# One text tile and six tiles of 122 grid tokens for a patch-embedding, attention and soft-MoE kernel, with another order of VectorE's work

## Chip, cores and metric

The kernel runs on one core of a Trainium2 chip. The metric is the device time of one launch, which handles the whole batch of 32 images, in microseconds (us).

## The reference

For each of 32 images a convolution of 16x16 patches with stride 8 gives 27x27 = 729 grid tokens of width 192; a class token stands before them and 77 text tokens behind, 807 in all. One transformer block follows:

```python
h = concat([cls, conv(x)]) + pos ; h = concat([h, txt])        # 807 x 192
q, k, v = layernorm(h) @ qkv_w.T + qkv_b                       # 12 heads of 16
h = h + softmax(q k^T / 4) v @ proj_w.T + proj_b
xn = l2_normalize(layernorm(h))
logits = xn @ l2_normalize(slots)                              # 8 experts x 4 slots
h = h + softmax(logits, slots) @ expert_mlp(softmax(logits, tokens)^T @ xn)
```

The published reference also has the l2 norm of the slots times a scale, exact GELU in the experts and a bias in each of their layers. All of it is in fp32.

## The kernel before

**Tiles.** The 807 tokens of an image stand in `NT = 7` tiles on the partitions. A tile holds four rows of the grid (`TG = 108` tokens) and seven text tokens (`TX = 7`), 115 in all (`TS`); the last holds 81 grid tokens, the class token and 35 text tokens, 117 in all (`TL`). So there are seven convolution tiles, and each is six matrix products in the program (lines 391 to 397), 12 matmul instructions in fp32.

**Software pipeline.** `images` (line 219) runs `step(i)` on every engine. In step `i` the attention of image `i` goes through `UNITS = 21` units: three groups of four heads (`g = u // 7`), and seven key tiles in each (`u % 7`). The rest of the work is filled into the units: the preparation of image `i + 1` or `i + 2` (convolution `conv`, transposes of the normalised tokens `xnT`, `qk`, `v`) through the PSUM bank `ps_a`, and what follows the attention for image `i - 1` (`proj`, transposes `x2T`, logits `lg`, `tok`, `xtT`, `xt`, `hidden`, `cT`, `yt`, `y`) through the PSUM bank `ps_c`. The table `FILLS` (line 192) says which fills stand in which unit; two more are in `WITH_PV` (line 199). Each bank holds one fill: TensorE may begin the next fill of a bank only when VectorE or ScalarE has read the one before out (semaphores `a_drained`, `c_drained`).

**TensorE** in a unit (line 563): scores of the next unit, first pair (line 502, four matmuls); `weigh`, probabilities times v into `ps_o` (line 518); a `WITH_PV` fill, if there is one; scores, second pair; then the fills of the unit in their order.

**ScalarE** in a unit (line 634): four exponentials of the next unit (line 601), the first part of each `qk` fill (line 618), the copy of each `x2T` fill (line 628), the exponential of the slot weights (line 648), and in some units half of a `guess` (lines 608 and 611): 1/den as exp(-ln den) over 128x808, which table `GUESS` (line 631) places.

**VectorE** in a unit (line 988): the `WITH_PV` fill; in units 6, 13 and 20 `collect`, which copies `ps_o` out (lines 832 to 849); the drains of the unit's fills; `factor2` and `normalise` (lines 794 to 811) in the units of `NORM1` and `NORM2`; the statistics (`stats1`, `stats2`, `combine`); `divide` in the units of `DIVIDE` (lines 851 to 870: one Newton step, and oT times it, each operation over 128x808); and `gelu` parts 1 and 2, a chain of some 18 small operations, in the unit behind `hidden`.

**GpSimd** raises variances to the power -0.5 for both layer norms (lines 1040 to 1053). **SyncE's queue** issues the DMAs: it loads `x` and text, writes `parts` (q and k in pieces) to a scratch in DRAM and loads them back in another layout, and stores `y`. Each engine's queue is served in program order.

Behind the main loop stands a second pass over all images that runs only if a bound on the logits is passed; it does not run on these inputs.

The lines on which the order of VectorE's work rests:

```python
NORM1 = (AT["conv", 3] + 1, AT["conv", 6] + 1)
NORM2 = (AT["proj", 1] + 1, AT["proj", 3] + 1)
WEIGHTS, GELU = AT["xtT", 0], AT["hidden", 0] + 1
DIVIDE = {11: (0, 0, 1), 12: (0, 2), 19: (1, 0, 1, 2), 1: (2, 0, 1), 2: (2, 2, 3)}
```

Of the kernel before, what the change touches and what calls it, by code (L numbers as in the profile page):

```python
# [21 lines left out]
GR = 4  # L22
TG = GR * G
TGL = G * G - (NT - 1) * TG
TX = 7
TS = TG + TX
TL = N - (NT - 1) * TS
NP = N + 1
HF = NP // 2
# [18 lines left out]
    x_loaded=48, txt_loaded=32, a_filled=21, a_drained=21, stats_done=7, a_chain=2,  # L48
# [5 lines left out]
    max_ready=1, weights_exp=1, hidden_ready=1, out_written=80,  # L54
# [10 lines left out]
def early_fusion(nc, B, t, scr_parts, scr_shift, out):  # L65

    with ExitStack() as ctx:
# [26 lines left out]
        pos = sb("pos_sb", [TG, NT, D])  # L94
# [46 lines left out]
        oT = sb("oT", [128, NG, NP])  # L141
# [9 lines left out]
        lgT = sb("lgT", [4 * NS, 2 * TS + 2])  # L151
# [34 lines left out]

        def rows(tile):
            return TL if tile == NT - 1 else TS
# [5 lines left out]
            (("proj", 2), ("conv half", 5), ("proj", 3)), (("conv", 5), ("x2T", 0)), (("x2T", 1), ("conv", 6)),  # L194
# [35 lines left out]
        def _(sp):  # L230
            def load_x(a):

                sp.wait_ge(sem["a_filled"], upto("a_filled", a - 1, a_nth["conv", NT - 1]))
# [13 lines left out]
            load(tokb[:], t["tok_b"].partition_broadcast(TG))  # L247
# [880 lines left out]
```

## Time and profile before

| | |
|---|---|
| median of 3 runs | 3593.68 us (3586.16 to 3598.04) |
| profiled execution | 3590.42 us, its span 3588.6 us |
| TensorE busy | 3287.6 us, 92% of the span |
| ScalarE busy | 2427.6 us, 68% |
| VectorE busy | 1753.7 us, 49% |
| mean granted clock of TensorE | 0.964 |

The span is from the first to the last instruction that the profiler saw; the execution's own time is 1.8 us longer. TensorE's busy time is of pipelined matmuls with modelled ends. The granted clock is in parts of full speed, which is 2.4 GHz; 0.50 is 1.2 GHz. One step of the pipeline (21 units, one image) takes some 106 to 109 us in the middle of the run.

### The profile page before, as it was taken

Reading aid. Unit: us, or ns where it says so; the run is one execution under the profiler, and the core shown is the slowest. Engines: PE = TensorE matmul, PEld = TensorE weight load, DVE = VectorE, ACT = ScalarE, POOL = GpSimd, SP = SyncE. Lnnn points to the kernel's source line nnn. Section 1 sums busy time; section 2 is a strip of 40 time slices with the busy share of each in tenths; the row PEclk is TensorE's granted clock in tenths of the full one; section 3 lists DMA queues with packets and bytes.
Section 4 is the critical chain, followed back from the end, with each engine's and each line's share of the span. In section 5 each row is a group of like instructions: output and inputs, shape, how many; then the busy total and the mean of one; then the engine's idle time right before and its main releaser. Section 6 shows DMA issues by size and latency. Waiting matters only on the chain.

```text
span 3588.6 us, 61573 instructions
## 1 busy us (share of the span) xinstructions
PE 3287.6 (92%) x24456; PEld 1781.2 (50%) x24456; DVE 1753.7 (49%) x5418; ACT 2427.6 (68%) x3233; POOL 233.2 (6%) x325
## 2 busy tenths in 40 slices
PE   4999999999999999999999999999999999999985
PEld 3455555555545455545555545555455455545533
DVE  3244555554545544555554545544545454555534
ACT  0676677676677776676776777776676776676772
POOL 0000000000000000000000000000000000000000
PEclk7999999999999999999999999999999999999996
DMA  2333243333233223233333233323243333243220
GB/s 73 85 74 80 64 91 78 70 64 86 67 91 79 70 62 90 64 91 77 70 71 83 64 91 81 70 69 81 63 91 80 69 68 83 64 91 77 56 49 15
DMA packets 115390, 264.04 MB, mean 74 GB/s; under 512 B 24235, under 2 KB 53305, under 8 KB 115093
## 3 DMA queue, kind: packets, MB, share of 16 engines
q1 hardware_dynamic: 115092, 260.01, 31.9%
q8 instruction: 195, 3.19, 0.4%
q14 instruction: 103, 0.84, 0.1%
HBM read 160.60 MB, written 99.26 MB: 72 GB/s over the span
## 4 chain that ended last, share of the span: by engine, by line
PE 73%; DVE 15%; issue 5%; ACT 5%; DMA 0%; DVEq 0%; POOL 0%; SPq 0%; POOLq 0%; ACTq 0%
PE ps_o L518 21%; PE ps_s L502 16%; PE ps_a L414 8%; PE ps_c L433 5%; PE ps_a L391 4%; PE ps_a L421 4%; PE ps_a L397 3%; ACT probs L601 3%; PE ps_c L486 3%; PE ps_a L393 2%; PE ps_a L395 2%; PE ps_c L440 1%; DVE den L849 1%; PE ps_a L407 1%; DVE den L859 1%
## 5 line engine op out<-in xcount | busy, mean ns | idle before, releaser
L601 ACT ACTIVATE probs<-ps_s 115x808 f32<-115x808 f32 (+1 forms) x2688 | 2111.9, 841 | 731.1 <-PE ps_s L502 730.4
L518 PE MATMUL ps_o<-probs,v 115*17 115x404 f32 (+1 forms) x10752 | 1075.5, 515 | 3.2 <-ACT probs L601 1.5
L502 PE MATMUL ps_s<-Qs,Ks 48*115 48x404 f32 (+1 forms) x5376 | 873.8, 398 | 49.0 <-ACT probs L601 48.8
L502 PEld LDWEIGHTS ps_s<-Qs,Ks 48*115 48x115 f32 (+1 forms) x5376 | 392.4, 177 | 706.9 <-ACT probs L601 516.2
L518 PEld LDWEIGHTS ps_o<-probs,v 115*17 115x17 f32 (+1 forms) x10752 | 243.5, 97 | 515.6 <-issue 470.0
L414 PE MATMUL ps_a<-xnT,w_qk_sb 96*128 96x404 f32 x768 | 321.6, 543 | 5.8 <-DVE parts L734 4.1
L722 DVE TENSOR_TENSOR h<-ps_a,pos_sb 108x192 f32<-108x192 f32 (+1 forms) x224 | 78.5, 350 | 502.0 <-PE ps_a L397 493.8
L618 ACT ACTIVATE parts<-ps_a,b_qk_sb 128x404 fp32r<-128x404 f32 x192 | 114.7, 597 | 276.6 <-PE ps_a L414 275.1
L734 DVE SCALAR_TENSOR_TENSOR parts<-ps_a,b_qk_sb,parts 128x404 fp32r<-128x404 f32 x192 | 122.6, 639 | 316.7 <-ACT parts L618 316.7
L391 PE MATMUL ps_a<-w_conv_sb,xa_sb 128*108 128x192 f32 (+1 forms) x896 | 198.7, 345 | 35.7 <-DVE h L722 24.5
L433 PE MATMUL ps_c<-w_p_sb,oT 128*117 128x192 f32 x896 | 179.7, 342 | 51.6 <-DVE oT L870 49.0
L1040 POOL TENSOR_TENSOR ve<-mv,const 117x4 f32<-117x4 f32 x64 | 32.4, 507 | 2554.0 <-DVE mv L791 2554.0
L886 DVE TENSOR_TENSOR h<-ps_c,h 117x384 f32<-117x384 f32 (+1 forms) x128 | 65.0, 508 | 262.7 <-PE ps_c L433 262.7
L433 PEld LDWEIGHTS ps_c<-w_p_sb,oT 128*117 128x117 f32 x896 | 145.5, 185 | 81.4 <-issue 76.9
L414 PEld LDWEIGHTS ps_a<-xnT,w_qk_sb 96*128 96x128 f32 x768 | 139.6, 198 | 90.1 <-issue 31.8
L397 PE MATMUL ps_a<-w_conv_sb,xa_sb 128*108 128x192 f32 (+1 forms) x896 | 183.7, 328 | 0.0
L925 DVE SCALAR_TENSOR_TENSOR y<-ps_c,crec,h 117x192 f32<-117x192 f32 x224 | 84.3, 412 | 203.3 <-PE ps_c L486 203.3
L421 PE MATMUL ps_a<-w_v_sb,xnT 96*117 96x192 f32 (+1 forms) x896 | 179.2, 339 | 3.9 <-DVE parts L734 2.8
L391 PEld LDWEIGHTS ps_a<-w_conv_sb,xa_sb 128*108 128x108 f32 (+1 forms) x896 | 134.0, 171 | 78.0 <-issue 38.2
L745 DVE COPY v<-ps_a 117x384 f32<-117x384 f32 (+1 forms) x128 | 64.8, 506 | 203.8 <-PE ps_a L421 203.8
L421 PEld LDWEIGHTS ps_a<-w_v_sb,xnT 96*117 96x117 f32 (+1 forms) x896 | 145.8, 184 | 30.5 <-issue 23.5
L397 PEld LDWEIGHTS ps_a<-w_conv_sb,xa_sb 128*108 128x108 f32 (+1 forms) x896 | 147.5, 171 | 1.7
(135 smaller groups left out, 3070.7 us busy)
## 6 DMA issues: line engine op xcount, KB each, us to landing
scr_parts<-parts SPq DMA_DIRECT2D x96, 808.0 KB, 3.3
Qs<-scr_parts SPq DMA_DIRECT2D x576, 101.0 KB, 3.7
Ks<-scr_parts SPq DMA_DIRECT2D x576, 101.0 KB, 5.0
xa_sb<-in_x SPq DMA_DIRECT2D x32, 756.0 KB, 4.6
out<-y SPq DMA_DIRECT2D x32, 486.0 KB
xb_sb<-in_x SPq DMA_DIRECT2D x64, 189.0 KB, 5.2
out<-y SPq DMA_DIRECT2D x32, 60.8 KB
h<-in_txt SPq DMA_DIRECT2D x32, 31.5 KB
```

The lines of the kernel that those rows point to most:

```text
L391: mm(o, xa[:, 0, G * (r0 + dr):G * (r0 + dr + g)], w_conv[:, 2 * dr], start=(dr == 0), stop=False)
L397: last = mm(o, xa[:, 1, G * (r0 + dr):G * (r0 + dr + g)], w_conv[:, 2 * dr + 1], start=False, stop=(dr == 1))
L414: last = mm(bank[:, 0:HF], w_qk[:, kk, 128 * c:128 * c + 128], xnT[0:96, kk, hf * HF:hf * HF + HF], start=(kk == 0), stop=(kk == 1))
L421: last = mm(bank[0:TL, n * D:n * D + D], xnT[0:kp, kk, TS * tile:TS * tile + TL], w_v[0:kp, kk], start=(kk == 0), stop=(kk == 1), skip_gro ...
L433: last = mm(bank[0:TL, n * D:n * D + D], oT[:, slab, TS * tile:TS * tile + TL], w_p[:, slab], start=(slab == 0), stop=(slab == 1), skip_gr ...
L486: last = mm(bank[0:TL, n * D:n * D + D], cT[:, tile % 2], yt[:, tile // 2], start=True, stop=True, skip_group_check=True)
L502: last = mm(ps_s[0:m, hf, r, 0:HF], Ks[64 * r:64 * r + kr, buf, pair, TS * tile:TS * tile + m], Qs[64 * r:64 * r + kr, buf, pair, hf * HF: ...
L518: last = mm(ps_o[32 * j:32 * j + HD + 1, hf, 0:HF], v[0:m, b % 2, tile, 4 * g + j], probs[0:m, (b + unit) % 2, j, hf * HF:hf * HF + HF], s ...
L601: nc.scalar.activation(probs[0:m, (b + unit) % 2, 2 * pair:2 * pair + 2, hf * HF:hf * HF + HF], ps_s[0:m, hf, :, 0:HF], ACT.Exp).then_inc( ...
L618: nc.scalar.activation(parts[:, (a + c) % 2, 0, hf * HF:hf * HF + HF], ps_a[:, 0:HF], ACT.Identity, bias=b_qk[:, c:c + 1])\
L734: V.scalar_tensor_tensor(parts[:, buf, 1, cols], ps_a[:, 0:HF], b_qk[:, c:c + 1], parts[:, buf, 0, cols], ALU.add, ALU.subtract)\
L925: last = V.scalar_tensor_tensor(y[:, tile], ps_c[0:TL, n * D:n * D + D], crec[:, column(tile):column(tile) + 1], h2[:, tile], ALU.mult, AL ...
```

## The change

Tile `t` now begins at grid token `122 t`: six tiles hold the 729 grid tokens (five of 122 and one of 119), and the seventh holds the 77 text tokens and the class token, 78 rows. `first(tile)` gives the first token of a tile. There are six convolution tiles, and the text is one DMA instead of two, the output four instead of five. The matmuls of `v` and `proj` read 122 columns from `first(tile)` for every tile; `xnT` and `oT` are made wider (851 columns) for that.

The fills stand in other units. VectorE copies `x2T` out, where ScalarE did. In each unit of VectorE, `divide`, `gelu` parts 1 and 2, `factor2` with `normalise` for the second layer norm, and the second half of the first layer norm now come first, ahead of `collect` and of the drains; `divide` is in one piece per group, in units 9, 19 and 2. `guess` moves: its two halves are in units 7 and 8, 16 and 18, 0 and 1.

```diff
-GR = 4
-TG = GR * G
-TGL = G * G - (NT - 1) * TG
-TX = 7
-TS = TG + TX
-TL = N - (NT - 1) * TS
+NC = NT - 1
+TS = 122
+TL = TS
...
+WIDE = G * G + TL
...
-    x_loaded=48, txt_loaded=32, a_filled=21, a_drained=21, stats_done=7, a_chain=2,
+    x_loaded=48, txt_loaded=16, a_filled=20, a_drained=20, stats_done=7, a_chain=2,
...
+        def first(tile):
+
+            return N if tile == NT else min(TS * tile, G * G)
+
         def rows(tile):
-            return TL if tile == NT - 1 else TS
+            return first(tile + 1) - first(tile)
...
-            (("proj", 2), ("conv half", 5), ("proj", 3)), (("conv", 5), ("x2T", 0)), (("x2T", 1), ("conv", 6)),
-            (("v", 0), ("x2T", 2)), (("v", 1), ("x2T", 3)), (("xnT", 2), ("tok", 0), ("xnT", 3)), (("qk", 0),),
-            (("v", 2),), (("qk", 1), ("xt", 0)), (("hidden", 0), ("qk", 2)), (("cT", 0), ("qk", 3)),
-            (("yt", 0), ("qk", 4)), (("y", 0), ("v", 3), ("y", 1)), (("y", 2), ("qk", 5), ("y", 3)),
-            (("conv", 0),), (("conv", 1),))
+            (("proj", 2), ("conv half", 5), ("proj", 3)), (("conv", 5), ("x2T", 0)), (("v", 0), ("x2T", 1)),
+            (("v", 1), ("x2T", 2)), (("xnT", 2), ("x2T", 3), ("xnT", 3)), (("qk", 0), ("tok", 0)), (("qk", 1),),
+            (("v", 2),), (("qk", 2), ("xt", 0)), (("hidden", 0), ("qk", 3)), (("cT", 0), ("qk", 4)),
+            (("qk", 5), ("yt", 0)), (("y", 0), ("v", 3)), (("y", 1), ("conv half", 0)), (("y", 2), ("conv", 0)),
+            (("y", 3), ("conv", 1)))
         WITH_PV = {10: ("lg", 0), 13: ("xtT", 0)}
-        A_FROM, C_FROM = 19, 3
+        A_FROM, C_FROM = 18, 3
...
             def load_txt(a):
+                if a >= 1:
+
+                    sp.wait_ge(sem["stats_done"], upto("stats_done", a - 1, NT))
...
-            GUESS = ((7, 10), (17, 18), (20, 0))
-            GUESSED = lambda i, u: i if u >= NT - 1 else i - 1
+            GUESS = ((7, 8), (16, 18), (0, 1))
+            GUESSED = lambda i, u: i if u >= NT else i - 1
...
-            NORM1 = (AT["conv", 3] + 1, AT["conv", 6] + 1)
-            NORM2 = (AT["proj", 1] + 1, AT["proj", 3] + 1)
+            NORM1 = (AT["conv", 3] + 1, AT["conv", NC - 1] + 1)
+            NORM2 = (AT["proj", 1] + 1, AT["proj", 3] + 2)
             WEIGHTS, GELU = AT["xtT", 0], AT["hidden", 0] + 1
-            DIVIDE = {11: (0, 0, 1), 12: (0, 2), 19: (1, 0, 1, 2), 1: (2, 0, 1), 2: (2, 2, 3)}
+            DIVIDE = {2: NG - 1, 9: 0, 19: 1}
...
+                    if u in DIVIDE and live(i if u >= NT else i - 1):
+                        for part in range(4 if DIVIDE[u] == NG - 1 else 3):
+                            divide(i if u >= NT else i - 1, DIVIDE[u], part)
+                    if u == GELU and live(i - 1):
+                        gelu(i - 1, 1)
+                        gelu(i - 1, 2)
+                    for part in range(2):
+                        if u == NORM2[part] and live(i - 1):
+                            factor2(i - 1, part)
+                            normalise(x2[:, :, 0:D], h2, mv2, sc2[:, 1], part, "x2_ready")
+                    if u == NORM1[1] and live(i + 1):
+                        norm1(i + 1, 1)
                     if u in WITH_PV and live(c_image(i, u)):
                         finish(c_image(i, u), WITH_PV[u])
```

Three places show what this does to VectorE's queue in the middle of the run.

VectorE before, from the end of the GELU chain to the drain of `yt` and of `qk` 4 (units 15 and 16; `pd`, `pn` are the two polynomials, `hm` the masked hidden layer, `yt` the experts' output):

```order
L950 SCALAR_TENSOR_TENSOR pd<-pd,u 96x64
L952 TENSOR_SCALAR pd<-pd 96x64
L953 RECIPROCAL pd<-pd 96x64
L954 TENSOR_TENSOR pn<-pn,pd 96x64
L955 SCALAR_TENSOR_TENSOR pn<-pn,u 96x64
L957 SCALAR_TENSOR_TENSOR hm<-pn,mask_sb 96x128 x2
L918 TENSOR_TENSOR yt<-ps_c,b_up_sb 32x192 x4
```

The same place now, with the drains of `cT`, `qk` 4 and `qk` 5 behind the chain:

```order
L951 SCALAR_TENSOR_TENSOR pd<-pd,u 96x64
L953 TENSOR_SCALAR pd<-pd 96x64
L954 RECIPROCAL pd<-pd 96x64
L955 TENSOR_TENSOR pn<-pn,pd 96x64
L956 SCALAR_TENSOR_TENSOR pn<-pn,u 96x64
L958 SCALAR_TENSOR_TENSOR hm<-pn,mask_sb 96x128 x2
L905 COPY cT<-ps_c 128x244
L726 SCALAR_TENSOR_TENSOR parts<-ps_a,b_qk_sb,parts 128x404
L730 TENSOR_REDUCE top<-parts 128x1
L726 SCALAR_TENSOR_TENSOR parts<-ps_a,b_qk_sb,parts 128x404
L730 TENSOR_REDUCE top<-parts 128x1
L919 TENSOR_TENSOR yt<-ps_c,b_up_sb 32x192 x4
```

The chain moved from the end of unit 15 to its head, and `yt` from the first fill of unit 16 to the second.

VectorE before, in unit 5 (`h` out of `ps_c` is the drain of a `proj` fill, `sc` the factor of the second layer norm, `x` its result):

```order
L886 TENSOR_TENSOR h<-ps_c,h 117x384
L886 TENSOR_TENSOR h<-ps_c,h 117x192
L798 TENSOR_TENSOR sc<-pow 117x4
L801 TENSOR_SCALAR sc<-sc 117x4
L803 RECIPROCAL sc<-sc 117x4
L805 TENSOR_TENSOR sc<-sc,pow 117x4
L811 TENSOR_SCALAR x<-h,mv,sc 117x192 x4
```

And now:

```order
L790 TENSOR_TENSOR sc<-pow 122x4
L793 TENSOR_SCALAR sc<-sc 122x4
L795 RECIPROCAL sc<-sc 122x4
L797 TENSOR_TENSOR sc<-sc,pow 122x4
L803 TENSOR_SCALAR x<-h,mv,sc 122x192 x4
L882 TENSOR_TENSOR h<-ps_c,h 122x384
L882 TENSOR_TENSOR h<-ps_c,h 122x192
```

The drains of `proj` 2 and `proj` 3 now stand behind the normalisation, and that behind GpSimd's power.

VectorE now, in unit 9 (`den` and `oT` are the division of group 0, in units 11 and 12 before; the copies are the drains of `xnT` 2, `x2T` 3 and `xnT` 3):

```order
L848 TENSOR_TENSOR den<-den,rec 128x808
L851 SCALAR_TENSOR_TENSOR den<-den,rec 128x808
L856 SCALAR_TENSOR_TENSOR oT<-oT,den 128x808
L720 COPY xnT<-ps_a 96x319
L887 COPY x2T<-ps_c 96x319
L720 COPY xnT<-ps_a 96x319
```

Three operations over 128x808 now stand ahead of the first drain of that unit.

## Rows read from the trace of the kernel before

**Rows 1.** The chain of work that ended last, by engine (page).

```profile
PE 73%; DVE 15%; issue 5%; ACT 5%; DMA 0%; DVEq 0%; POOL 0%; SPq 0%; POOLq 0%; ACTq 0%
```

**Rows 2.** Waits in total over the run: who waited for whom, us, times, longest.

```profile
PE ps_c L482 <- DVE hm L957: 82.9, 32, 3.9
PE ps_c L433 <- DVE oT L870: 49.0, 31, 7.7
PE ps_s L502 <- ACT probs L601: 48.8, 122, 0.9
PE ps_c L453 <- DVE max_diag L894: 31.9, 32, 1.9
```

**Rows 3.** Timeline: start us, us; convolution on TensorE, tiles of 81 and 108.

```profile
1744.76 0.49 PE L393 MATMUL ps_a<-w_conv_sb,xb_sb 128*81 128x192 f32 x2
1745.08 0.49 PE L395 MATMUL ps_a<-w_conv_sb,xb_sb 128*81 128x192 f32 x2
...
1804.81 0.49 PE L393 MATMUL ps_a<-w_conv_sb,xb_sb 128*108 128x192 f32 x2
1805.13 0.49 PE L395 MATMUL ps_a<-w_conv_sb,xb_sb 128*108 128x192 f32 x2
```

**Rows 4.** Groups by line and form: weight loads of the convolution, busy us, mean ns.

```profile
L397 PEld LDWEIGHTS ps_a<-w_conv_sb,xa_sb 128*108 128x108 f32 x768 | 128.2, 175 | 0.2
...
L397 PEld LDWEIGHTS ps_a<-w_conv_sb,xa_sb 128*81 128x81 f32 x128 | 19.3, 151 | 1.5
```

**Rows 5.** Stretches: us, busy of PE, PEld, DVE, ACT, POOL, PEclk, DMA share, GB/s.

```profile
1614.40:1723.50 109.10, 102.65 (x764) 55.47 (x764) 54.14 (x169) 75.90 (x102) 7.32 (x10) 0.97 0.34 75
1723.50:1829.40 105.90, 99.54 (x764) 54.42 (x764) 54.10 (x168) 75.74 (x102) 7.32 (x10) 1.00 0.34 77
...
1682.00:1686.50 4.50, 4.50 (x25) 1.41 (x24) 1.12 (x2) 2.18 (x3) 0.00 (x0) 0.50 1.06 139
```

**Rows 6.** Timeline of oT up to 3500 us: last division of each image, first and last start.

```profile
L870 DVE TENSOR_TENSOR oT<-oT x31: 999/1000/1002, 213.9 to 3431.6; 128x808 f32<-128x808 f32 x31
```

**Rows 7.** Timeline: the GELU chain's start, and the waits at yt and at proj.

```profile
1785.05 0.18 DVE L944 TENSOR_SCALAR pd<-u 96x64 f32<-96x64 f32 x1
...
1788.56 0.89 PE L482 MATMUL ps_c<-w_up_sb,hm 96*128 96x192 f32 x4 [2.62 <-DVE hm L957]
...
1830.60 1.53 PE L433 MATMUL ps_c<-w_p_sb,oT 128*117 128x192 f32 x8 [1.37 <-DVE oT L870]
```

**Rows 8.** Timeline: the guess in unit 20 and the scores that follow.

```profile
1812.23 0.88 ACT L608 ACTIVATE rec<-den 128x808 f32<-128x808 f32 x1 [1.93 <-DVE den L849]
...
1813.89 0.44 PE L502 MATMUL ps_s<-Qs,Ks 48*115 48x404 f32 x2 [0.77 <-ACT probs L601]
```

**Rows 9.** Timeline of unit 5: power on GpSimd, drain, proj 3, factor, normalise.

```profile
1733.23 1.64 POOL L1053 TENSOR_TENSOR pow<-ve,const 117x8 f32<-117x8 f32 x1
...
1735.16 0.56 DVE L886 TENSOR_TENSOR h<-ps_c,h 117x384 f32<-117x384 f32 x1 [2.44 <-PE ps_c L433]
...
1735.93 0.81 PE L433 MATMUL ps_c<-w_p_sb,oT 128*117 128x192 f32 x4
...
1737.06 0.15 DVE L798 TENSOR_TENSOR sc<-pow 117x4 f32<-117x4 f32 x1
...
1737.86 1.25 DVE L811 TENSOR_SCALAR x<-h,mv,sc 117x192 f32<-117x192 f32 x4
```

**Rows 10.** Timeline: three transposes, a unit's first scores, its first fill; one division.

```profile
1760.26 0.46 PE L407 MATMUL ps_a<-ident_sb,xn 115*96 115x115 f32 x3
1760.65 0.62 PE L502 MATMUL ps_s<-Qs,Ks 48*115 48x404 f32 x4
...
1763.24 1.62 PE L414 MATMUL ps_a<-xnT,w_qk_sb 96*128 96x404 f32 x4
...
1766.57 0.99 DVE L856 TENSOR_TENSOR den<-den,rec 128x808 f32<-128x808 f32 x1
```

**Rows 11.** Groups by line and form: VectorE's copies of xnT out of PSUM.

```profile
L728 DVE COPY xnT<-ps_a 96x460 f32<-96x460 f32 x64 | 39.9, 624 | 5.8 <-PE ps_a L407 5.8
...
L728 DVE COPY xnT<-ps_a 96x347 f32<-96x347 f32 x64 | 32.7, 511 | 5.2 <-PE ps_a L407 4.3
```

More of the change, by code:

```diff
@@ L405, in prepare @@
                     hf, tiles = quads[k]
-                    for n, tile in enumerate(tiles):
-                        last = nc.tensor.transpose(bank[0:96, n * TS:n * TS + rows(tile)],
+                    for tile in tiles:
+                        c0 = first(tile) - first(tiles[0])
+                        last = nc.tensor.transpose(bank[0:96, c0:c0 + rows(tile)],
                                                    xn[0:rows(tile), tile, 96 * hf:96 * hf + 96],
@@ L420, in prepare @@
                             kp = 96 + kk
-                            last = mm(bank[0:TL, n * D:n * D + D], xnT[0:kp, kk, TS * tile:TS * tile + TL],
+                            last = mm(bank[0:TL, n * D:n * D + D], xnT[0:kp, kk, first(tile):first(tile) + TL],
                                       w_v[0:kp, kk], start=(kk == 0), stop=(kk == 1), skip_group_check=True)
@@ L432, in finish @@
                         for slab in range(2):
-                            last = mm(bank[0:TL, n * D:n * D + D], oT[:, slab, TS * tile:TS * tile + TL],
+                            last = mm(bank[0:TL, n * D:n * D + D], oT[:, slab, first(tile):first(tile) + TL],
                                       w_p[:, slab], start=(slab == 0), stop=(slab == 1), skip_group_check=True)
@@ L438, in finish @@
                     hf, tiles = quads[k]
-                    for n, tile in enumerate(tiles):
-                        last = nc.tensor.transpose(bank[0:96, n * TS:n * TS + rows(tile)],
+                    for tile in tiles:
+                        c0 = first(tile) - first(tiles[0])
+                        last = nc.tensor.transpose(bank[0:96, c0:c0 + rows(tile)],
                                                    x2[0:rows(tile), tile, 96 * hf:96 * hf + 96],
@@ L445, in finish @@
                         for q in range(4):
-                            n = 2 * TS if q < 3 else TL
-                            last = mm(bank[NS * q:NS * q + NS, 0:n], slots[:, kk], x2T[:, kk, 2 * TS * q:2 * TS * q + n],
+                            c0, n = first(2 * q), 2 * TS if q < 3 else rows(NC)
+                            last = mm(bank[NS * q:NS * q + NS, 0:n], slots[:, kk], x2T[:, kk, c0:c0 + n],
                                       start=(kk == 0), stop=(kk == 1), tile_position=(0, NS * q))
@@ L501, in scores @@
                     for r in range(2):
[L502 removed]
+                        last = mm(ps_s[0:m, hf, r, 0:HF], Ks[64 * r:64 * r + kr, buf, pair, first(tile):first(tile) + m],
                                   Qs[64 * r:64 * r + kr, buf, pair, hf * HF:hf * HF + HF], start=True, stop=True,
@@ L546, in maxima @@
                     pe.wait_ge(sem["m_drained"], upto_shifted("m_drained", a, 84))
-                    for q, tile in enumerate(tiles):
-                        last = nc.tensor.transpose(ps_s[0:NH, 0, n, q * TS:q * TS + rows(tile)],
+                    for tile in tiles:
+                        c0 = first(tile) - first(tiles[0])
+                        last = nc.tensor.transpose(ps_s[0:NH, 0, n, c0:c0 + rows(tile)],
                                                    mx[0:rows(tile), tile], ident[0:rows(tile), 0:rows(tile)])
@@ L725, in prepare @@
                     hf, tiles = quads[k]
-                    c0 = TS * tiles[0]
-                    c1 = TS * tiles[-1] + rows(tiles[-1])
+                    c0 = first(tiles[0])
+                    c1 = first(tiles[-1] + 1)
                     V.tensor_copy(xnT[0:96, hf, c0:c1], ps_a[0:96, 0:c1 - c0]).then_inc(sem["a_drained"], 1)
@@ L1000, in step @@
                             prepare(a_image(i, u), fill)
[L1001 removed]
+                        elif fill[0] not in PREPARES and live(c_image(i, u)):
                             finish(c_image(i, u), fill)
[L1003 to L1009 removed]
+                            if fill[0] == "hidden":
+                                gelu(c_image(i, u), 0)
                     for fill in FILLS[u]:
                         after_fill(i, u, fill)
+                    if u == NORM1[0] and live(i + 1):
+                        norm1(i + 1, 0)
                     if u == C_FROM - 1:
```

130 lines of the change are left out of this document (54 added, 76 removed).

## The prediction

> **What bounds the kernel now.** I began with the chain that ended last [rows 1]: TensorE holds 73% of it, VectorE 15%, ScalarE 5%. TensorE is the bound, and at places it stands still for VectorE, though that engine is idle half of the time. So the next view was the waits in total [rows 2]. Four of them matter: the experts' second matmul waits for the GELU chain (`hm`, 83 us), the first `proj` for the last division (`oT`, 49), the scores for ScalarE's exponentials (49), and `tok` for `max_diag` (32). The timeline of one image shows each as a gap in TensorE's row: 2.62 us at `yt` and 1.37 at `proj` [rows 7], 0.77 at the scores of unit 0 [rows 8]. The stretches [rows 5] show a further cost. Two neighbouring images take 109.1 and 105.9 us with the same work; in the longer one the granted clock is 0.97, and in the 4.5 us from 1682.0 it is 0.50, which is 1.2 GHz. That fall comes right behind a wait for `hm`. The image with clock 1.00 has a gap of 2.62 us too, so such a gap is followed by a fall only sometimes; no fall follows the 1.37 us at `proj` in these images. Over 30 periods the mean is (3431.6 - 213.9) / 30 = 107.26 us [rows 6].
>
> **The tiles.** One of seven convolution tiles goes, with its 12 matmul instructions, a drain and its place between two units. Two instructions take 0.32 us from start to start [rows 3], so the tile takes 12 x 0.16 = 1.95 us, about 2.0 with its switch from the neighbours, and all of it is on TensorE's path: 32 x 2.0 = 64 us. The tiles that stay get wider. From 81 to 108 columns the spacing stays 0.32 us [rows 3], so I take 122 at the same. The load itself does grow, 151 to 175 ns, 0.9 ns a column [rows 4]; it lies beside the matmuls. The scores, exponentials and `weigh` keep their number (seven key tiles) and their free sizes. The 78-row text tile is no cheaper, since the time goes by the free size, and no dearer. Transposes stream the same 807 tokens in all.
>
> The Trainium skill (TensorE: Matmul & The Clock Gate, Part 3) says that a weight load overlaps running matmuls only when it goes to other rows of the array; the convolution's loads use all 128 rows, so by that rule each wider load would be paid in full. The trace disagrees: 27 columns more moved the spacing by nothing. The rule's result is a rival below.
>
> **The DMAs** are one text load and one store fewer per image, of the same bytes. `load_txt` gets a wait for the statistics of the image before (ready early in unit 7). Behind it on SyncE's queue stands `write_parts`, whose data come with `qk` 1 in unit 11, so it hides. The `qk` fills end in unit 16 instead of 18, and the reloads have more room.
>
> **The order on VectorE.** A unit begins on TensorE with scores, `weigh` and scores; its first fill starts 2.59 us after its start [rows 10]. Work at the head of VectorE's unit is thus free up to about 2.6 us, and beyond if the first fill's drain is not needed at once.
> - GELU, units 14 to 16: the chain runs some 3.4 us (from 1785.05 to just before `yt` at 1788.56 [rows 7]). It now starts at the head of unit 15 and is followed by the drains of `cT` and of two `qk`; `yt` is the second fill of unit 16. I count it ready about a us into unit 16, four ahead of need. The 83 us go. `yt`'s own drain ends only about 0.2 us before `y` 0 wants it; that is the thinnest cover here.
> - `oT`: the guess halves go to units 0 and 1, the four operations to the head of unit 2. They end before unit 3's first fill by some 2 us. 49.0 less the 7.7 of the run's last image [rows 2], where nothing covers it: 41 us go.
> - `tok` now has a `qk` fill (1.6 us [rows 10]) between `lg` and itself, more than the 0.95 or so a time that the 32 us are: all go.
> - ScalarE sat 1.93 us before the guess in unit 20, waiting for `collect`, and the scores then waited 0.77 [rows 8] and twice a little more. With the guess in units 0 and 1 `den` is long there. Of the 49 us I take 37 (1.2 an image); the rest lies at the run's ends.
> - `x2T`'s copies move from ScalarE to VectorE, about 2.2 us an image (twice some 0.62, twice some 0.5 [rows 11]). VectorE has 54 of 106 us busy [rows 5] and no `x2T` is needed at once. Cost nothing, but for unit 9 below.
>
> **What is late next.** Two heads are not covered.
> - Unit 5: `factor2` and `normalise` now stand ahead of the drain of `proj` 2, and `proj` 3 needs that drain. GpSimd's power ends at 1734.87; then 0.8 us of small operations (1737.06 to 1737.86), 1.2 of `normalise`, 0.56 of the drain: 1737.55. `proj` 3 starts at 1735.93 now [rows 9]. New wait: 1.6 us.
> - Unit 9: the division starts about 0.6 us into the unit, behind the drain of `x2T` 2 and the guess's second half, takes 3 x 1.03, and the copy of `xnT` 2 another 0.51 [rows 10, 11]: ready at 4.25. `xnT` 3 would start at 2.6 + 2 x 0.39 = 3.4 (three transposes take 0.39 [rows 10]). New wait: 0.85 us.
> Together 2.45 us an image, 31 times: 76 us.
>
> **The clock.** 107.26 - 105.9 = 1.36 us an image [rows 5, 6], 41 us. With the 2.62 us gap gone the longest regular one is 1.6, nearer to the 1.37 that no fall follows; I take the 41 us as gained.
>
> **The sum.** The profiled execution took 3590.4 us, 3.3 below the median of the runs. 3590 - 64 (tile) - 83 - 41 - 32 - 37 (waits) - 41 (clock) + 76 (new waits) = **3368 us**.
>
> **The rivals.**
> - *The clock still falls.* The wait in unit 5 is longer than the harmless 1.37 us, and the wait at `proj` is the only row for a gap of that size. If every second image still loses 3.2 us: 3368 + 41 = 3409.
> - *A third wait.* The drains are queued behind long heads at five places, and the cover of `y` 0 is 0.2 us. One to two us an image more: 3399 to 3430. Against it: elsewhere I find a us or more of room.
> - *Wide weights show.* At 0.9 ns a column [rows 4] the removed tile saves 81 x 12 x 0.9 = 0.9 us less, since the convolution's total of 729 columns stays, and `v`, `proj` and `y` with 70 loads of 5 more columns lose 0.3: 1.2 x 32 = 38 us, 3406. Its evidence is the page's rule; the spacing of [rows 3] speaks against it.
> - *The heads are harmless.* If TensorE's queue hides units 5 and 9: 3368 - 76 = 3292. Against it: one bank holds one fill, and VectorE's queue is in order.
> - *The waits only move.* The gaps reappear at the same size elsewhere, and only the tile is gained: 3526.
> - *Slower.* The heads start late. Each head waits for another engine (the guess stands behind four exponentials on ScalarE, the power is GpSimd's), and every drain and `collect` queue behind it. The heads together are some 18 us an image. If two thirds of that reach TensorE, 12 us, the time is 3292 + 12 x 31 = 3664. It turns to a loss above (3590 - 3292) / 31 = 9.6 us; I find 2.45.
>
> **How the numbers follow.** The forecast 3368 has 0.55 (its own range 3345 to 3390); the clock 0.12; a third wait 0.12; wide weights 0.05; harmless heads 0.08; waits that only move 0.03; slower 0.03; no change within 0.3%, which is about what a measurement of this kernel can tell, 0.02. The range 3320 to 3415 leaves out the harmless heads, the last three and about half of the third wait, some 0.2. Faster 0.95, same 0.02, slower 0.03.
>
> **What would show it.** Right: 24 conv instructions fewer in two images; periods near 100 us; no wait for `hm` or `max_diag`; `proj` waiting for `oT` only at the run's end; new waits of `proj` for a drain (about 50 us in all) and of the `xnT` transposes for one (about 26); a granted clock near 1.00 from 200 to 3200 us. Wrong: a clock of 0.5 in the middle, conv matmuls spaced over 0.17 us, or a wait at `yt`, `y` or `weigh` of over half a us an image.

## The result, and the profile after

The changed kernel takes 3419.86 us (median of 4 runs, 3415.27 to 3429.05) against 3589.99 (4 runs, 3586.16 to 3598.04): ratio 0.9524, 95% interval 0.9501 to 0.9546. It is faster, as forecast, but 52 us above the 3368 of the forecast and 5 above the end of its range. The profiled execution took 3429.05 us.

The page of the changed kernel: its span, the busy time of TensorE and VectorE, and the chain that ended last, by engine.

```profile
span 3427.2 us, 60675 instructions
...
PE 3230.8 (94%) x24072; PEld 1758.7 (51%) x24072; DVE 1816.9 (53%) x5515; ACT 2381.2 (69%) x3105; POOL 234.0 (7%) x325
...
PE 85%; DVE 9%; POOL 2%; issue 1%; ACT 1%; DMA 0%; SPq 0%; POOLq 0%; ACTq 0%; DVEq 0%
```

The chain is TensorE's for 85% instead of 73% [rows 1]. TensorE's waits in the changed kernel (us in total, times, longest):

```profile
PE ps_c L433 <- DVE h L882: 51.5, 34, 4.2
PE ps_a L392 <- DVE h L714: 34.2, 4, 32.8
PE ps_a L407 <- DVE xnT L720: 27.6, 33, 1.2
PE ps_s L502 <- ACT probs L602: 10.0, 29, 0.8
...
PE ps_c L433 <- DVE oT L862: 7.2, 1, 7.2
...
PE ps_c L454 <- DVE max_diag L895: 3.2, 2, 1.9
```

Against [rows 2]: the wait for `hm` is gone, `oT` is left with 7.2 us in one image, ScalarE with 10.0 of 48.8, `max_diag` with 3.2 of 31.9. The first and third rows are new: the drain of `proj` 2 in unit 5 and the copy of `xnT` 2 in unit 9. The second row is the setup.

The timeline of one image in the changed kernel shows both heads, the wider convolution, and the store at the end:

```profile
1258.33 1.64 POOL L1057 TENSOR_TENSOR pow<-ve,const 122x8 f32<-122x8 f32 x1
...
1260.00 0.16 DVE L790 TENSOR_TENSOR sc<-pow 122x4 f32<-122x4 f32 x1 [2.17 <-POOL pow L1057]
...
1260.82 1.25 DVE L803 TENSOR_SCALAR x<-h,mv,sc 122x192 f32<-122x192 f32 x4
1261.98 0.55 DVE L882 TENSOR_TENSOR h<-ps_c,h 122x384 f32<-122x384 f32 x1
...
1262.58 0.91 PE L433 MATMUL ps_c<-w_p_sb,oT 128*122 128x192 f32 x4 [1.46 <-DVE h L882]
...
1263.98 2.67 PE L518 MATMUL ps_o<-probs,v 78*17 78x404 f32 x16
...
1283.90 0.48 PE L407 MATMUL ps_a<-ident_sb,xn 122*96 122x122 f32 x3 [0.84 <-DVE xnT L720]
...
1338.58 0.49 PE L393 MATMUL ps_a<-w_conv_sb,xb_sb 128*122 128x192 f32 x2
1338.90 0.49 PE L395 MATMUL ps_a<-w_conv_sb,xb_sb 128*122 128x192 f32 x2
...
3410.38 0.42 DVE L926 SCALAR_TENSOR_TENSOR y<-ps_c,crec,h 122x192 f32<-122x192 f32 x1 [1.09 <-PE ps_c L486]
3410.82 8.72 SPq L316 DMA_DIRECT2D out<-y  x4
```

GpSimd's power ends at 1259.97, then come the factor (four small operations), `normalise` and the drain, and `proj` 3 stood still for 1.46 us. Convolution at 122 columns is spaced 0.32 us, as at 81 and 108 [rows 3]. And right behind the 1.46 us wait `weigh` takes 2.67 us for 16 matmuls, where 1.55 is usual: the clock has fallen.

Stretches of the changed kernel, with the columns of [rows 5]:

```profile
2578.10:2677.30 99.20, 96.91 (x754) 52.93 (x753) 55.86 (x171) 74.43 (x97) 7.34 (x10) 1.00 0.38 82
...
1262.50:1265.50 3.00, 2.92 (x20) 1.41 (x24) 1.62 (x10) 1.58 (x2) 0.34 (x2) 0.80 0.00 0
1265.50:1268.50 3.00, 3.00 (x15) 1.45 (x8) 2.10 (x7) 1.18 (x2) 1.32 (x1) 0.50 0.00 0
...
10.00:15.00 5.00, 2.26 (x9) 1.96 (x8) 3.82 (x5) 0.00 (x0) 0.00 (x0) 1.00 0.13 52
15.00:20.00 5.00, 0.00 (x0) 0.00 (x0) 3.95 (x11) 0.00 (x0) 0.00 (x0) 0.50 0.13 51
...
600.00:1200.00 600.00, 586.28 (x4411) 321.17 (x4410) 327.17 (x992) 435.02 (x567) 44.05 (x60) 0.97 0.35 79
```

Last divisions of the changed kernel, in two stretches of the run (count, first and last start):

```profile
L862 DVE TENSOR_TENSOR oT<-oT x15: 999/1001/1001, 1041.8 to 2475.7; 128x808 f32<-128x808 f32 x15
...
L862 DVE TENSOR_TENSOR oT<-oT x7: 1001/1001/1001, 2578.1 to 3173.3; 128x808 f32<-128x808 f32 x7
```

There are two kinds of image. From 2578.1 on a period is (3173.3 - 2578.1) / 6 = 99.2 us at a clock of 1.00. Up to 2475.7 it is (2475.7 - 1041.8) / 14 = 102.42, and each holds a fall of the clock. A fall thus costs 3.2 us. I count one as a stretch of 5 us with a granted clock under 0.95; between 200 us and the last image the changed kernel has 23, from 240 to 2490 in every image, and none behind, though the wait in unit 5 goes on at 1.44 to 1.47 us up to 3189. The kernel before has 18 behind its 30 waits of 2.62 us, the last at 3295, also in a pattern: every second image from 820 to 2110, every image from 2430 to 2970. Most of what the forecast lost, it lost on the clock.

A clean image set against the clean one of [rows 5], 105.9 to 99.2, is 6.7 us shorter: TensorE's busy time is 2.6 us less (99.54 to 96.91) and its idle time 4.1 less (6.36 to 2.29).

### The profile page after: what moved, and what is told of

Same layout as the page of the kernel before. It is cut to its first block, busy times and chain, and to the rows that moved or that the text cites. A ratio compares the mean times of both kernels' runs of the same rounds, so it can differ in the third digit from the quotient of the medians.

```text
span 3427.2 us, 60675 instructions
## 1 busy us (share of the span) xinstructions
PE 3230.8 (94%) x24072; PEld 1758.7 (51%) x24072; DVE 1816.9 (53%) x5515; ACT 2381.2 (69%) x3105; POOL 234.0 (7%) x325
## 4 chain that ended last, share of the span: by engine, by line
PE 85%; DVE 9%; POOL 2%; issue 1%; ACT 1%; DMA 0%; SPq 0%; POOLq 0%; ACTq 0%; DVEq 0%
PE ps_o L518 27%; PE ps_s L502 20%; PE ps_a L414 9%; PE ps_a L421 5%; PE ps_a L397 4%; PE ps_a L392 4%; PE ps_c L433 4%; PE ps_c L486 3%; PE ps_a L395 2%; PE ps_a L393 2%; POOL pow L1057 2%; DVE x L803 1%; PE ps_c L441 1%; DVE den L851 1%; DVE h L882 1%
## 5 line engine op out<-in xcount | busy, mean ns | idle before, releaser
L602 ACT ACTIVATE probs<-ps_s 122x808 f32<-122x808 f32 (+2 forms) x2688 | 2117.4, 840 | 817.0 <-PE ps_s L502 810.7
L518 PE MATMUL ps_o<-probs,v 122*17 122x404 f32 (+2 forms) x10752 | 1072.5, 518 | 0.4 <-ACT probs L602 0.4
L502 PE MATMUL ps_s<-Qs,Ks 48*122 48x404 f32 (+2 forms) x5376 | 867.8, 399 | 10.4 <-ACT probs L602 10.0
L502 PEld LDWEIGHTS ps_s<-Qs,Ks 48*122 48x122 f32 (+2 forms) x5376 | 393.7, 178 | 642.1 <-ACT probs L602 461.1
L518 PEld LDWEIGHTS ps_o<-probs,v 122*17 122x17 f32 (+2 forms) x10752 | 250.4, 98 | 494.2 <-issue 493.5
L433 PE MATMUL ps_c<-w_p_sb,oT 128*122 128x192 f32 x896 | 181.7, 343 | 58.7 <-DVE h L882 51.5
L392 PE MATMUL ps_a<-w_conv_sb,xa_sb 128*122 128x192 f32 (+1 forms) x768 | 170.1, 345 | 44.0 <-DVE h L714 34.2
L421 PE MATMUL ps_a<-w_v_sb,xnT 96*122 96x192 f32 (+1 forms) x896 | 179.0, 339 | 5.3 <-DVE parts L726 2.7
L397 PE MATMUL ps_a<-w_conv_sb,xa_sb 128*122 128x192 f32 (+1 forms) x768 | 174.1, 354 | 0.0
L392 PEld LDWEIGHTS ps_a<-w_conv_sb,xa_sb 128*122 128x122 f32 (+1 forms) x768 | 125.4, 187 | 72.9 <-DVE h L714 35.6
L421 PEld LDWEIGHTS ps_a<-w_v_sb,xnT 96*122 96x122 f32 (+1 forms) x896 | 144.9, 186 | 31.3 <-issue 23.0
L397 PEld LDWEIGHTS ps_a<-w_conv_sb,xa_sb 128*122 128x122 f32 (+1 forms) x768 | 145.7, 205 | 0.0
```

Source lines behind the costliest of these rows:

```text
L392: mm(o, xa[:, 0, at(dr)], w_conv[:, 2 * dr], start=(dr == 0), stop=False)
L397: last = mm(o, xa[:, 1, at(dr)], w_conv[:, 2 * dr + 1], start=False, stop=(dr == 1))
L421: last = mm(bank[0:TL, n * D:n * D + D], xnT[0:kp, kk, first(tile):first(tile) + TL], w_v[0:kp, kk], start=(kk == 0), stop=(kk == 1), skip ...
L433: last = mm(bank[0:TL, n * D:n * D + D], oT[:, slab, first(tile):first(tile) + TL], w_p[:, slab], start=(slab == 0), stop=(slab == 1), ski ...
L502: last = mm(ps_s[0:m, hf, r, 0:HF], Ks[64 * r:64 * r + kr, buf, pair, first(tile):first(tile) + m], Qs[64 * r:64 * r + kr, buf, pair, hf * ...
L518: last = mm(ps_o[32 * j:32 * j + HD + 1, hf, 0:HF], v[0:m, b % 2, tile, 4 * g + j], probs[0:m, (b + unit) % 2, j, hf * HF:hf * HF + HF], s ...
```

## The experiments

Times are medians. Kernels measured together share their runs of the kernel before, and the ratio is to those: e1 to e4 on one chip, e5 and e7 to e9 on a second, e6 and e10 on a third, e11 and e12 on a fourth, e13 and e14 on a fifth. The changed kernel was not run again beside them. The kernel before took 3590 to 3600 us in these groups, so a difference across groups is uncertain by some 10 us. Falls are counted in the profiled execution alone. Seven of the kernels below add work that no output uses (e7, e8, e10, e11) or compute convolution products more than once (e9, e13, e14); none leaves anything out.

**e1: is it the unit 5 wait that the clock falls behind?** Theory A: yes, and the fall goes with it. Theory B: the falls come from something else, and only the wait goes. The changed kernel with `norm2` part 0 moved behind the drain of `proj` 2:

```diff
-                        if u == NORM2[part] and live(i - 1):
-                            factor2(i - 1, part)
+                    if u == NORM2[1] and live(i - 1):
+                        norm2(i - 1, 1)
...
+                            if fill == ("proj", 2):
+                                norm2(c_image(i, u), 0)
```

> The changed kernel, but the first factor and normalisation of the second layer norm stand behind the drain of proj 2 in unit 5 instead of ahead of it. Theory A: the clock falls because of the wait of proj 3 for that drain (1.46 us an image). Then the wait goes (51 us over the run shrink to under 8, at the run's end), the granted clock stays at 1.00 in the middle, periods are near 97.5 us instead of 102.4, and the time is 3420 - 46 (waits) - 79 (22 falls of 3.6 us) = 3295. Rival B: the falls come from the pattern of work as such, or attach to the next wait (0.84 us in unit 9). Then the waits go but the falls stay: about 3374.

3301.33 us, ratio 0.9184 [0.9143, 0.9224]. There is no fall in the whole main loop. In e1's waits the drain is left with 2.6 us at the run's end, and the row of `xnT` is as it was; behind it stands e1's main loop as one stretch, with the clock at 1.00:

```profile
PE ps_a L407 <- DVE xnT L720: 27.7, 33, 1.2
```

```profile
220.00:3130.00 2910.00, 2884.46 (x22448) 1579.64 (x22442) 1658.32 (x5111) 2222.15 (x2897) 220.07 (x300) 1.00 0.37 83
```

118 us for a wait of 51: the other 67 are for the most part the clock, as 23 falls of 3.2 us are 74. A holds.

**e2: the division too.** e1 with `DIVIDE = {2: NG - 1, 12: 0, 19: 1}` (unit 12 instead of 9).

> The same, and the division of group 0 moves from unit 9 to the head of unit 12, so that xnT 3 need not wait. Theory A: 26 us less than the kernel with the first edit alone, 3269, no regular wait of TensorE over 0.3 us, clock 1.00. Rival B: falls stay, about 3348. Rival C: unit 9 has too little TensorE work (3.8 us) and ScalarE bounds it, so little of the 26 us comes back: within 8 us of the first edit alone.

3280.28 us, 0.9130 [0.9090, 0.9170]; the wait for `xnT` fell from 27.7 to 10.9, no falls. 16.8 us less of waiting gave 21, not the 26 expected: 0.30 us an image of that wait stay. This wait costs about what its row says, and brings no falls with it.

**e3: the tiles alone.** New tiles and DMAs, but fills, division and GELU in the old order, and the copies of `x2T` on ScalarE (`copy_x2T`).

```diff
-            DIVIDE = {2: NG - 1, 9: 0, 19: 1}
+            DIVIDE = {11: (0, 0, 1), 12: (0, 2), 19: (1, 0, 1, 2), 1: (2, 0, 1), 2: (2, 2, 3)}
...
-            GUESS = ((7, 8), (16, 18), (0, 1))
+            GUESS = ((7, 10), (17, 18), (20, 0))
...
+            def copy_x2T(c, k):
```

> The new tiles with the order of work of the kernel before (fills, divisions, GELU, guess, x2T on ScalarE), only the seventh convolution taken out of unit 7. Theory A: the convolution tile is 2.0 us of TensorE, but unit 7 is left with one short fill and ScalarE's exponentials bound it at about 4.0 us, so 1.3 us an image are gained: about 3590 - 43 = 3547, with the waits for hm, oT, max_diag as before. Rival: all 2.0 us count, 3526. Rival W (wide weight loads cost): 3564 or more.

3602.98 us, 1.0011 [0.9987, 1.0036]: nothing gained, a clear miss. e3's waits, its timeline where fills got short, and one of its clean images:

```profile
PE ps_s L502 <- ACT probs L602: 73.0, 209, 0.8
```

```profile
1853.98 0.45 PE L502 MATMUL ps_s<-Qs,Ks 48*122 48x404 f32 x2 [0.20 <-ACT probs L602]
1854.72 0.45 PE L502 MATMUL ps_s<-Qs,Ks 48*122 48x404 f32 x2 [0.29 <-ACT probs L602]
```

```profile
604.70:710.20 105.50, 98.33 (x754) 52.99 (x754) 53.74 (x167) 75.54 (x102) 7.33 (x10) 1.00 0.34 77
```

Scores now wait for ScalarE 209 times, 73.0 us, instead of 122 times and 48.8 [rows 2]. A clean period is 105.5 us against 105.9 [rows 5]: TensorE's busy time falls by 1.2 us instead of the tile's 2, and its idle time grows by 0.8. So I take it that with a tile's 2 us off TensorE, ScalarE's exponentials, guess and `x2T` copies bound those units; no run changes ScalarE's work in this order. And the first images begin 13 us later (first last-division at 226.7 us, 213.9 in [rows 6]), which takes back what the loop gains.

**e9: what a tile costs in the new order.** e2, with all six products of convolution tile 4 computed twice.

> The kernel with both edits, with the six matrix products of convolution tile 4 done twice (12 more matmul instructions an image, the same result). Theory A: in the new order a convolution tile is 2.0 us on TensorE's path: 3280 + 32 x 2.0 = 3344. Rival: as in the old order, where the missing tile gave back 0.4 us an image, other engines bound the units: within 15 us of 3280.

3343.53 us, 0.9304: 63.3 us over e2 (62.6 by the ratios), 1.98 an image, and no falls. In the new order the tile lies wholly on the path. So the saved 64 us are real there, and not in e3's.

**e6: the `x2T` copies.** e2 with these copies back on ScalarE.

```diff
-                        elif fill[0] not in PREPARES and live(c_image(i, u)):
+                        elif fill[0] not in PREPARES and fill[0] != "x2T" and live(c_image(i, u)):
...
+                nc.scalar.activation(x2T[:, hf, c0:c1], ps_c[0:96, 0:c1 - c0], ACT.Identity)\
+                    .then_inc(sem["c_drained"], 1)
```

> The kernel with both edits (norm behind the drain, division in unit 12), with the copies of x2T back on ScalarE. Theory: neither engine is late for them, so 3280 within 10 us. Rival S: as in the old order with the new tiles, ScalarE has the guess and two x2T copies in units 7 and 8 and holds back the scores: 0.5 to 1.5 us an image, 3295 to 3325, with a wait of the scores for the exponentials above 25 us in all.

3325.5 us, 0.9237: 45 us slower than e2 (38 by the ratios), against an expected 10 at most and at the rival's upper end. Its waits for exponentials, and one image of e2 and one of e6:

```profile
PE ps_s L502 <- ACT probs L602: 26.4, 87, 0.8
```

```profile
608.30:705.30 97.00, 96.70 (x755) 53.06 (x754) 55.50 (x172) 74.43 (x97) 7.35 (x10) 1.00 0.37 84
```

```profile
613.70:712.00 98.30, 97.32 (x754) 53.21 (x753) 53.74 (x168) 75.77 (x101) 7.36 (x10) 1.00 0.36 83
```

The waits are 16 us more than e2's 10.6 (30 times). The period is 98.3 us against 97.0, and half of that is TensorE's busy time with the same matmuls, 97.32 against 96.70: most of it is in the scores, whose 3840 matmuls over 122 columns take 634.0 us instead of 615.1. That is some 39 us in the loop; e6's last two images are 8 us longer than e2's. The move was not neutral; it gains.

**e4: the kernel before with the GELU early.** Parts 1 and 2 of `gelu` go to the head of unit 15, nothing else.

```diff
+                    if u == GELU and live(i - 1): 
+                        gelu(i - 1, 1)
+                        gelu(i - 1, 2)
```

> The kernel before with one edit: parts 1 and 2 of the GELU stand at the head of VectorE's unit 15. Theory A: the wait for hm (83 us) goes and the falls of the clock that followed it go too (about 41 us): 3590 - 83 - 41 = 3466, clock near 1.00. Rival B: the falls attach to the 1.37 us wait at proj or another: 3507 or above.

3458.51 us, 0.9615 [0.9573, 0.9656]. All falls vanish, though the 1.37 us at `proj` stay in each image (`oT` 49.0 us, 31 times). Three moved lines earn 141 of the 170 us: 83 of wait, the rest for the most part clock.

**e5: the edges.** e2, with `pos` and `tok_b` padded to 128 partitions, and the store of the grid cut in two.

```diff
-        pos = sb("pos_sb", [TS, NC, D])
+        pos = sb("pos_sb", [128, NC, D])
...
-                put(dst[1:1 + first(NC - 1)].rearrange("(t p) d -> p t d", p=TS), y[0:TS, 0:NC - 1])
+                grid = dst[1:1 + first(NC - 1)].rearrange("(t p) d -> p t d", p=TS)
+                put(grid[0:112], y[0:112, 0:NC - 1])
+                put(grid[112:TS], y[112:TS, 0:NC - 1])
```

> The kernel with both edits (norm behind the drain, division in unit 12), with the position table padded to 128 partitions and loaded over all of them, and the big output store cut into 112 and 10 rows. Theory D: transfers over 122 partitions run on few of the 16 DMA engines (share 0.13, about 50 GB/s from 10 to 20 us, and again in the last 12 us), which puts 10 us on the setup and some 6 on the tail. Then VectorE's add of pos starts near 21 us instead of 31, the last division of image 0 near 211 us instead of 220, and the time is 3280 - 16 = 3264. Rival: the setup is bound by something else (the number of loads), no change.

3267.58 us, 0.9088 [0.9064, 0.9112], the fastest of all. Its stretches at the start:

```profile
5.00:10.00 5.00, 1.43 (x5) 1.43 (x5) 4.20 (x8) 0.00 (x0) 0.00 (x0) 1.00 1.05 315
10.00:15.00 5.00, 2.77 (x9) 2.25 (x8) 3.82 (x5) 0.00 (x0) 0.00 (x0) 1.00 0.69 188
```

From 10 us on its 16 DMA engines are 0.69 busy at 188 GB/s; in the changed kernel they are 0.13 busy at 52, with some 10 us more until the same setup operation starts (30.98 against 20.14). A share of 0.13 is that of two engines out of 16, an estimate. The end, from the last `y` drained to the last instruction, is 9.6 us instead of 16.4. I changed both at once, so which pieces each needs is not separated.

**e7 and e8: the wait made by hand.** e2 with a memset on VectorE ahead of the drain of `proj` 2, 1616 columns (e7) or 2600 (e8):

```diff
+        idle = sb("idle", [NH, 2600])
...
+                    if k == 2:
+                        V.memset(idle[:], 0.0)
```

> The kernel with both edits, plus one memset of 12x1616 on VectorE ahead of the drain of proj 2, which leaves TensorE a wait of about 1.0 us in unit 5. It adds work of no use. Theory A (the size of the wait decides on the fall of the clock, and 0.84 and 1.37 us were harmless elsewhere): 3280 + 31 x 1.0 = 3311, clock 1.00. Rival P (the place decides: a wait in unit 5 is followed by falls whatever its size): 3311 + 79 = 3390.

> The same with a memset of 12x2600: a wait of about 1.8 us in unit 5. Theory A: longer than the 1.46 us of the changed kernel, so falls in most images: 3280 + 31 x 1.8 = 3336, and 22 to 31 falls of 3.5 us: 3413 to 3445. Rival: falls only now and then, under 10: below 3371.

e7: 3339.67 us, 0.9289, 1 fall. e8: 3457.51 us, 0.9624, 25 falls. Both waits came out longer than the 1.0 and 1.8 us meant, and both times lie above theory A's. The wait rows of e7 and of e8:

```profile
PE ps_c L434 <- DVE h L889: 44.5, 34, 2.3
```

```profile
PE ps_c L434 <- DVE h L889: 77.3, 34, 3.3
```

An image waits 1.29 us in e7 and 2.31 in e8. So 1.29 is nearly harmless in these runs and 2.31 is not. e8's falls leave out every fifth image (754, 1266, 1778, 2290, 2802 us).

**e10 and e11: as long a wait elsewhere.** e2 with reductions on VectorE ahead of the last addition of `oT`, so that the first `proj` waits in unit 3: 1.43 us in e10, and 2.28 in e11, whose slabs are (6, 6, 6, 2).

```diff
+                    for n, slabs in enumerate((6, 6, 4)):
+                        V.tensor_reduce(idle[:, n:n + 1], w_conv[:, 0:slabs], axis=AX.XY, op=ALU.max)
```

> The kernel with both edits, plus three reductions of no use ahead of the last addition into oT in unit 2, which leave TensorE a wait of about 1.5 us at proj 0 in unit 3, and perhaps 0.4 at xnT 0 behind it. Theory A (the size decides): falls of the clock as with the 1.46 us in unit 5 of the changed kernel, in most images: 3280 + 31 x 1.9 + 60 to 90 = 3400 to 3430. Rival P (the place decides, unit 3 is harmless): 3339, clock 1.00.

> The 1.43 us wait of the first proj in unit 3, which cost no fall of the clock, is lengthened by 0.9 us to about 2.3 us, the size that gave 25 falls in unit 5. Base: 3348 us + 31 x 0.9 = 3376 us. If the place protects (what TensorE does around unit 3): no or few falls, 3370 to 3385 us. If the size decides and 1.43 was just under it: 18 to 27 falls in the middle of 29 images at about 3.7 us each, 3440 to 3480 us.

e10: 3348.05 us, 0.9305, no fall, where theory A had falls in most images; its wait is 0.03 us shorter than the changed kernel's. e11: 3388.64 us, 0.9420 [0.9390, 0.9449], between the two expectations, with 11 falls. After the first image they come at 330, 630, 930 and so on to 3030, in every third image and in no other. Two neighbouring images of e11, each just behind its 2.3 us wait:

```profile
531.00:534.00 3.00, 2.75 (x26) 1.23 (x28) 1.76 (x5) 1.58 (x2) 0.00 (x0) 1.00 0.00 0
631.00:634.00 3.00, 3.00 (x21) 1.45 (x24) 1.75 (x4) 1.36 (x2) 0.00 (x0) 0.56 0.00 0
```

The place protects nothing, and the size decides nothing alone: the same wait is followed by a fall in one image and not in the next two.

**e12: same wait, other period.** The changed kernel with only its division moved to unit 12, as in e2.

> The changed kernel with only its division moved from unit 9 to unit 12; the wait of about 1.46 us for the drain in unit 5 stays in every image, the period gets some 0.55 us shorter. If the size of the unit 5 wait alone decides: 20 or more falls in the middle of 30 images, 3420 - 17 = 3395 to 3405 us. If the falls hang on something beside it (the length of the period, the second wait in unit 9 4 units later), their number changes clearly: under 12 falls, 3340 to 3375 us.

3356.25 us, 0.9327 [0.9301, 0.9354]: 64 us faster for 17 us of wait. The drain's wait is all there:

```profile
PE ps_c L433 <- DVE h L882: 51.8, 34, 4.2
```

But only 5 falls follow it in the middle of the run (530, 1520, 1625, 2515, 2615). Its clean period is 98.7 us, 0.5 shorter.

**e13 and e14: only the moment.** Both keep the changed kernel's waits and add products of convolution tile 4, which leave no gap: three in every image (e13, shown), or six in image 12 alone (e14).

```diff
+                    for _ in range(3 if kind == "conv" and k == 4 else 0):
+                        mm(o, xa[:, 0, at(0)], w_conv[:, 0], start=True, stop=True)
```

> Three products of convolution tile 4 are computed twice more work for TensorE, without a gap: 3 x 0.33 = 1.0 us an image, 32 us in all. The waits of unit 5 (1.46 us) and unit 9 stay. If size and place of the wait decide: 23 falls again, 3420 + 32 = 3440 to 3460 us. If the moment decides, that is how the wait lies to something of the chip's own rhythm: the number of falls changes clearly (as in the kernel with the moved division, 5), under 14, 3372 to 3425 us.

> Six products more in one image only (image 12, near 1400 us), 2.0 us once. Up to there everything is as in the changed kernel: a fall in every image. If size and place decide: the falls go on as before to about 2490 us, 3422 us. If the moment decides: from that image on the falls stop or thin out, for at least some images, 3385 to 3415 us.

e13: 3425.18 us (3421.66 to 3427.2), 0.9538. It has 32 us more work and takes 5 more, as the theory of the moment had it (at its upper end, 3425). The falls come in every third image (440, 745, 1050 to 3175), 10 instead of 23, behind a wait of unchanged size:

```profile
PE ps_c L435 <- DVE h L884: 51.4, 34, 4.2
```

e14: 3410.81 us (3401.55 to 3436.43), 0.9523 [0.9481, 0.9565]. Its extra products stand at 1214 us. I had expected everything ahead of them to go as in the changed kernel. It didn't: e14's stretches, and its last divisions late in the run:

```profile
600.00:1200.00 600.00, 586.23 (x4547) 320.53 (x4548) 338.89 (x1040) 450.03 (x587) 44.15 (x60) 1.00 0.36 83
...
2400.00:3000.00 600.00, 586.22 (x4406) 320.73 (x4406) 329.54 (x1011) 433.97 (x567) 44.14 (x60) 0.97 0.34 78
```

```profile
L864 DVE TENSOR_TENSOR oT<-oT x11: 999/1001/1001, 2114.3 to 3138.5; 128x808 f32<-128x808 f32 x11
```

From 600 to 1200 us this is the changed kernel's code with its waits, and the clock is 1.00; the changed kernel's own execution had 0.97 there. From 2030 to 3155 e14 falls in every image, with a period of (3138.5 - 2114.3) / 10 = 102.4 us, the same as in the changed kernel. So one and the same code at one and the same wait (1.46 us in every image of both) runs with or without falls, and here falls in each image once it has begun. e14's four executions, on one chip, are up to 35 us apart, what eleven falls of 3.2 us cost. This doesn't test the shift, since there were no falls to be stopped by it. It also weakens e12 and e13 as tests of the period: on a chip that need not be the changed kernel's, and in other executions, fewer falls need not come from the half or whole microsecond that was moved.

The waits and what followed, over some 30 images each:

| kernel | wait, us | unit | falls in the main loop (profiled execution) |
|---|---|---|---|
| changed | 0.84 | 9 | none behind it |
| e7 | 1.29 | 5 | 1 |
| e4 | 1.37 | 3 | 0 |
| e10 | 1.43 | 3 | 0 |
| changed, e12, e13, e14 | 1.46 | 5 | 23, 5, 10, 12 |
| e11 | 2.28 | 3 | 11 |
| e8 | 2.31 | 5 | 25 |
| before | 2.62 | 16 | 18 |

## Why the prediction was right or wrong

**The failed step is the clock term**: "nearer to the 1.37 that no fall follows; I take the 41 us as gained". Last divisions of the kernel before and of the changed one, without the run's end:

```profile
L870 DVE TENSOR_TENSOR oT<-oT x30: 999/1000/1002, 213.9 to 3338.0; 128x808 f32<-128x808 f32 x30
```

```profile
L862 DVE TENSOR_TENSOR oT<-oT x30: 999/1001/1001, 222.6 to 3173.3; 128x808 f32<-128x808 f32 x30
```

The 29 periods of the changed kernel take 2950.7 us, and 29 clean ones of 99.2 would take 2877: falls cost 74 us. The kernel before took 3124.1, and 29 clean ones of 106.0 (from one last division to the next, 105.9 to 106.0) would take 3074: it lost 50. So the term was +24, not -41: 65 us wrong. It had a smaller slip too: 107.26 is a mean over 30 periods, of which the last, 93.6 us, belongs to the run's end, so 41 was 9 too small. The first rival had the mechanism, but priced it with the same 41: a fall of 3.2 us in every second of 31 images is 50, and 3418, still short of 23 falls. The error was to let the length of a wait decide, and to take a wait of 1.6 us, longer than the one regular wait that no fall had followed, as harmless because it is nearer to 1.37 than to 2.62. [Rows 5] held the warning: the same 2.62 us was followed by a fall in one image and not in the next.

**The edges were left out.** "The DMAs are one text load and one store fewer per image, of the same bytes" looked at the loop. The setup operation on `pos` starts at 30.98 us instead of 21.20, as transfers over 122 partitions run at a share of 0.13, and the last store adds 7 (16.4 us behind the last `y` instead of 9.7): 17 us. e5 gets 12.7 back in its median: its first last-division is 12 us earlier than e2's and its end 6.8 shorter, while its last two images take 6 us longer, which I can't place.

**The tile, -64**: right in size (e9: 63), but the reason was too simple. "All of it is on TensorE's path" holds with the new order; with the old one e3 gained nothing.

**Wider columns**: right. The load went on growing by 0.9 ns a column (188 ns at 122 columns, 175 at 108 [rows 4]), and the spacing stayed. The Trainium skill (TensorE: Matmul & The Clock Gate, Part 3) says that a load overlaps running matmuls only when it goes to other rows of the array, which would put each of these loads on the path; the trace at 122 columns disagrees with that, where two matmuls and their two loads of 188 ns take 0.32 us, as it did at 108.

**The old waits, -83 -41 -32 -37**: right in size. They fell by 82.9, 41.8, 28.7 and 38.8. But ScalarE's part has a cause that I had priced at nothing: in e6 16 of its us come back with the `x2T` copies, and the copies on VectorE are worth 39 to 45 us in all. I had credited the guess alone; no run moves it by itself.

**The new waits, +76**: right in place and size, 1.46 and 0.84 us an image for the 1.6 and 0.85 forecast, 79 us in all with the run's ends. The forecast's own terms for unit 5 (1734.87 + 0.8 + 1.2 + 0.56) give 1737.43, not 1737.55, so 1.5 us.

**The sum again.** In a clean image the forecast had 2.0 + 2.62 + 1.37 + 0.95 + 1.2 - 2.45 = 5.7 us less. 6.8 came (106.0 to 99.2), 32 us more over 29 images. Of the 1.1 an image, some 0.7 is matmul time beyond the tile's 1.95, and e6 shows where it can come from: with the `x2T` copies on ScalarE an image holds 0.62 us more of it. Another 0.2 is the wait of `y`. The run's start and end were to gain 16 us, their share of the forecast, and lost 12, 17 of it by the transfers. 3368 + 65 (clock) - 32 (clean images) + 28 (start and end) = 3429, with 3429.05 measured in that execution.

**What stays open.** Why one execution falls and another doesn't. Falls in every image, in every third in e11 and e13, in four of five in e8, always behind a wait of unchanged size, show that something beside its length counts. That this is the moment of the wait is my reading and not shown: no run varies the moment with the rest held, and the chip is an untested rival for the counts of e12 and e13. Why the changed kernel's falls stop behind 2490 us at unchanged waits is open for the same reason.

## What to carry to other kernels

Cover a wait on TensorE even where it is short: behind a regular wait of 1.46 us the falls of the clock cost more than the wait (67 us beside 51), and whether they come differs between executions of the same code, so count them over the whole run before a wait is priced. Work at the head of an engine's queue is free only up to the drain that TensorE needs next; order it behind that drain. When a tile's height changes, look again at the transfers outside the loop, and at the second-busiest engine, which may take back what the first gives.

## What the hardware showed that I had not expected

- The granted clock falls in patterns that repeat with the loop: every image (changed kernel, period 102.4 us), four in five (e8), every second (kernel before, 820 to 2110 us), every third (e11, e13), with the wait the same in the images between. Behind waits of 0.84 to 1.43 us at most one fall came in a profiled execution; behind 1.46 us, 5 to 23.
- A fall costs 3.2 us in the changed kernel, twice the wait ahead of it, and 1.1 us in e11 (its last divisions start 100.9 us apart over an image with a fall, 99.8 without).
- Setup loads over 122 partitions left the DMA engines 0.13 busy at 52 GB/s; over 128 they ran 0.69 busy at 188 (e5), and over the kernel before's 108 alike, 0.68 at 190.
- Four copies out of PSUM moved from ScalarE to VectorE took 0.62 us an image off TensorE's busy time with the same matmuls, beside the waits (e6 against e2).
